# Context statistics in another stage, a maximum as a tree, and a reordered preparation

### Which function is being tuned?

```python
x = x + L0_xattn(layernorm(x), ctx)            # first cross-attention, 8 heads
x = x + L0_attn(layernorm(x))                  # 16 narrow heads
x = x + L0_ffn(layernorm(x))                   # 16 wide heads (64 features each), then 32 experts
x = x + L1_xattn(ctx, layernorm(x))            # second cross-attention, 2 heads
x = x + L1_attn(layernorm(x))
x = x + L1_ffn(layernorm(x))

def L1_xattn(x, latents, mask, ...):           # x is the context here
    xn, ln = layernorm(x), layernorm(latents)  # var over 96 features, + 1e-5
    q = ln @ Wq.T
    k, v = split(concat([xn @ Wkv.T, ln @ Wlkv.T], axis=1))
    attn = softmax(masked(rmsnorm(q) * SCALE @ rmsnorm(k).T))
    return (attn @ v) @ Wo.T + bo
```

### What does the change do?

It has four parts. The statistics leave the first cross-attention; the wide heads load the context again, into a buffer of their own, and VectorE makes the statistics of two batches in every turn, of the first batch between the two row sums and of the second ahead of the next turn's rotation. The powers on GpSimd leave the three later stages and are made in the wide heads, 26 columns a turn. In the second cross-attention the maximum over 14 tiles becomes a tree of four elementwise maxima instead of one and a reduction. Its preparation is reordered: GpSimd's fills wait for the normalized rows, the queries come before the latents' squares, and the products of queries through keys use two other banks and are copied by ScalarE alone.

```diff
-    STATS_AT = {9: (0, 5), 10: (5, 9), 12: (9, KT)}
...
             def dve_batch(dve, t, b, first_pair, follow):
...
-                    if k == 2:
-                        measure_context(dve, j)
-                    if k == 4:
-                        keep_variance(dve, j)
-                    if follow and k in STATS_AT:
-                        sum_context(dve, 1 - b, j + 1, *STATS_AT[k])
...
-                sum_context(dve, 0, 0, 0, KT)
                 by_pair(dve, dve_batch)
...
 def project_small_heads_stage(nc, m, name, w, rope, bias):
...
-                if rope:
-                    context_rstd(nc, m, pool, 0, 5)
...
-def wide_heads_stage(nc, m):
+def wide_heads_stage(nc, m, dram):
...
+        context, ctx6, ctx_mv = sb("context", [P, 2, KT, DC]), sb("ctx6", [P, KT, 6]), sb("ctx_mv", [P, KT, 2])
...
+            @block.sync
+            def _(sp):
...
+                sp.wait_ge(pads_set, 1)
+                for b in range(2):
+                    load(b, b)
+                with sp.Fori(1, PAIRS) as t:
+                    for b in range(2):
+                        sp.wait_ge(ctx_summed, 4 * t + 2 * b - 2)
+                        load(b, 2 * t + b)
...
+            def context_rstd(pool, t):
+
+                pool.wait_ge(ctx_measured, 4 * t + 4)
+                pool.sem_inc(m.turns_pool, 1)
+                cols = bass.ds(2 * KT * t, 2 * KT)
+                nc.gpsimd.tensor_tensor(m.ctx_rstd[:, cols], m.ctx_ve[:, cols], m.nhalf[:, 0:2 * KT], ALU.pow
+                                        ).then_inc(rstd_ready, 1)
+
             def pool_turn(pool, t, first):
                 for n in range(2):
                     rotate(pool, t + 1, n)
                 divide(pool, t, first)
+                if not first:
+                    context_rstd(pool, t - 1)
...
-            def softmax(dve, t):
-                for b in range(2):
-                    sm.less_max(dve, b, 2 * t + b, 4 + b)
-                for b in range(2):
-                    sm.sum(dve, b, 2 * t + b)
-
-            def dve_turn(dve, t, back, last):
+            def sum_context(dve, t, b):
+
+                ctx_loaded[b].wait(dve, 32 * t + 32)
+                if not (isinstance(t, int) and t == 0 and b == 0):
+                    dve.wait_ge(ctx_measured, 4 * t + 2 * b)
+                dve.sem_inc(m.turns_dve, 1)
+                for k in range(KT):
+                    ins = nc.vector.bn_stats(ctx6[:, k, :], context[:, b, k, :])
+                ins.then_inc(ctx_summed, 2)
+
+            def measure_context(dve, t, b):
+                dve.wait_ge(ctx_summed, 4 * t + 2 * b + 2)
+                dve.sem_inc(m.turns_dve, 1)
+                for k in range(KT):
+                    ins = nc.vector.bn_aggr(ctx_mv[:, k, :], ctx6[:, k, :])
+                ins.then_inc(ctx_measured, 1)
+                dve.wait_ge(ctx_measured, 4 * t + 2 * b + 1)
+                out = m.ctx_ve[:].rearrange("p (t b k) -> p t b k", b=2, k=KT)[:, bass.ds(t, 1), b, :]
+                nc.vector.tensor_scalar(out.rearrange("p o k -> p (o k)"), ctx_mv[:, :, 1], 1e-5, None, ALU.add
+                                        ).then_inc(ctx_measured, 1)
+
+            def dve_turn(dve, t, back, last, first=False):
                 if back:
                     attn_out(dve, t - 2)
+                if not first:
+                    sum_context(dve, t - 1, 1)
                 if not last:
                     for n in range(2):
                         rope(dve, t + 1, n, False)
-                softmax(dve, t)
+                for b in range(2):
+                    sm.less_max(dve, b, 2 * t + b, 4 + b)
+                if not first:
+                    measure_context(dve, t - 1, 1)
+                sm.sum(dve, 0, 2 * t)
+                sum_context(dve, t, 0)
+                sm.sum(dve, 1, 2 * t + 1)
+                measure_context(dve, t, 0)
...
                 dve_turn(dve, PAIRS - 1, True, True)
+                sum_context(dve, PAIRS - 1, 1)
+                measure_context(dve, PAIRS - 1, 1)
                 attn_out(dve, PAIRS - 2)
                 attn_out(dve, PAIRS - 1)
...
                 G.tensor_tensor(rstd[:], ve[:], m.nhalf[:, 0:PAIRS], ALU.pow).then_inc(rstd_ready.sem, 1)
+                rows_normed.wait(pool, PAIRS)
                 fill(qbd[:], 0.0, 5)
...
                 cols = slice(c * BANK, (c + 1) * BANK)
                 heads = qbd[:].rearrange("p b h i -> p (b h i)")[:, cols]
-                nc.tensor.matmul(ps[0:DC + 1, bank, :], WAkT[:], heads, start=True, stop=True).then_inc(u_made, 1)
-                if c >= 2:
-                    pe.wait_ge(ulat_copied, c - 1)
-                nc.tensor.matmul(ps[:, bank + 1, :], wlkT[:], heads, start=True, stop=True).then_inc(u_made, 1)
+                if c > 0:
+                    pe.wait_ge(u_copied, 2 * c - 1)
+                nc.tensor.matmul(ps[0:DC + 1, MB, :], WAkT[:], heads, start=True, stop=True).then_inc(u_made, 1)
+                if c > 0:
+                    pe.wait_ge(u_copied, 2 * c)
+                nc.tensor.matmul(ps[:, OB, :], wlkT[:], heads, start=True, stop=True).then_inc(u_made, 1)
...
             def take_max(dve, j):
                 dve.wait_ge(scaled, 3 * j + 3)
-                V.tensor_tensor(top[:], s[:, j % 2, 0:ALL // 2, :], s[:, j % 2, ALL // 2:ALL, :], ALU.max
-                                ).then_inc(pairs_ready, 1)
-                dve.wait_ge(pairs_ready, j + 1)
-                V.tensor_reduce(mx[:], top[:].rearrange("p k q -> p q k"), axis=AX.X, op=ALU.max
-                                ).then_inc(mx_ready, 1)
+                V.tensor_tensor(tops[:], s[:, j % 2, 0:7, :], s[:, j % 2, 7:14, :], ALU.max).then_inc(tops_ready, 1)
+                dve.wait_ge(tops_ready, 3 * j + 1)
+                V.tensor_tensor(tops[:, 0:3, :], tops[:, 0:3, :], tops[:, 3:6, :], ALU.max).then_inc(tops_ready, 1)
+                dve.wait_ge(tops_ready, 3 * j + 2)
+                V.tensor_tensor(tops[:, 0:2, :], tops[:, 0:2, :], tops[:, 2:7:4, :], ALU.max).then_inc(tops_ready, 1)
+                dve.wait_ge(tops_ready, 3 * j + 3)
+                V.tensor_tensor(mx[:], tops[:, 0, :], tops[:, 1, :], ALU.max).then_inc(mx_ready, 1)
...
-                dve.wait_ge(q_squared, 2)
-                chain.link(V.tensor_reduce(lat_n2[:].rearrange("p t h -> p (t h)"),
...
+                dve.wait_ge(q_squared, 2)
+                chain.link(V.tensor_reduce(lat_n2[:].rearrange("p t h -> p (t h)"),
...
                 for j in range(BATCHES + 1):
-                    if 0 < j < BATCHES:
+                    if j < BATCHES:
                         scale_scores(dve, j)
```

More of the change, by code:

```diff
@@ L186, in l0_stage @@
     ctxT_loaded = m.sem("l0_ctxT_loaded")
-    nat_loaded = [m.sem("l0_ctx_loaded_even"), m.sem("l0_ctx_loaded_odd")]
+    nat_loaded = [m.tally("ctx_loaded_even").sem, m.tally("ctx_loaded_odd").sem]
     ones_set = m.sem("l0_constants_set")
@@ L199, in l0_stage @@
     x_steps = m.sem("l0_x_steps")
-    ctx_summed, ctx_measured = m.sem("l0_ctx_summed"), m.sem("l0_ctx_measured")
-    STATS_AT = {9: (0, 5), 10: (5, 9), 12: (9, KT)}
     EVEN, ODD = (KT + 1) // 2, KT // 2
@@ L215, in l0_stage @@
         recip = sb("recip", [P, H])
-        ctx6, ctx_mv = sb("ctx6", [P, KT, 6]), sb("ctx_mv", [P, KT, 2])
         on = m.mq0[0:DC + 1]
@@ L261, in reload_nat @@
                     sp.wait_ge(nat_low, 2 * j - 2)
-                    sp.wait_ge(ctx_summed, 2 * j - 2)
                     load_nat(b, j)
@@ L610, in add_output @@
                                                    op0=ALU.mult, op1=ALU.add).then_inc(x_steps, 1)
[L612 to L633, removed]
             def dve_batch(dve, t, b, first_pair, follow):
@@ L690, in _ @@
                 split_T_high(dve, 1, 1)
-                sum_context(dve, 0, 0, 0, KT)
                 by_pair(dve, dve_batch)
-                dve.wait_ge(ctx_measured, 2 * BATCHES)
                 dve.wait_ge(rest_loaded, 16 * (len(m.loads) - m.n_first_loads))
@@ L706, in l0_stage @@
         m.tally("cross_" + n).close(count)
+    for n in ("even", "odd"):
+        m.tally("ctx_loaded_" + n).close(32 * PAIRS)
 HP = 8
[L712 to L718, removed]
 def project_small_heads_stage(nc, m, name, w, rope, bias):
@@ L1116, in _ @@
                 pool.wait_ge(rows_set, 3)
-                context_rstd(nc, m, pool, 5, 8)
-def wide_heads_stage(nc, m):
+def wide_heads_stage(nc, m, dram):
     ps = m.ps
@@ L1138, in wide_heads_stage @@
     bias_steps = m.sem("wide_bias_steps")
+    ctx_loaded = [m.tally("ctx_loaded_even"), m.tally("ctx_loaded_odd")]
+    pads_set, ctx_summed, ctx_measured = m.sem("wide_pads_set"), m.sem("ctx_summed"), m.sem("ctx_measured")
+    rstd_ready = m.sem("ctx_rstd_ready")
     with ExitStack() as ctx:
@@ L1147, in wide_heads_stage, with load @@
         oT = sb("oT", [P, HP, P])
+        context, ctx6, ctx_mv = sb("context", [P, 2, KT, DC]), sb("ctx6", [P, KT, 6]), sb("ctx_mv", [P, KT, 2])
         w = m.wq_c, m.wk_c
```

(77 more changed lines are left out.)

### What does the profiler show before the change?

The page is one execution under the profiler, slowest core; times in us unless marked ns, Lnnn a source line. Parts: engine busy times, 40 slices in busy tenths (PEclk is TensorE's granted clock), DMA queues, the critical chain, the costliest instruction groups (busy, mean ns, idle before and its releaser), DMA issues. The chain is left out here.

```text
span 1316.5 us, 21775 instructions
## 1 busy us (share of the span) xinstructions
PE 1120.9 (85%) x7039; PEld 880.2 (67%) x7059; DVE 846.4 (64%) x1937; ACT 567.0 (43%) x968; POOL 587.5 (45%) x449
## 2 busy tenths in 40 slices
PE   6998998999989677689886499978999867949998
PEld 4676766767667456356564399857999854737987
DVE  5689889779787477455542577768888844941122
ACT  3676766666666223133432144333444322403331
POOL 4477577567656362343332522175656504330110
PEclk9899999999999788699997599979999978958999
DMA  5153113112210000000000011172444200010110
GB/s 123 38 161 78 37 37 75 37 37 60 52 37 1 0 1 0 1 1 1 0 0 17 1 43 41 28 153 58 114 115 115 57 0 1 0 48 17 32 48 16
DMA packets 89760, 55.47 MB, mean 42 GB/s; under 512 B 65278, under 2 KB 84843, under 8 KB 89707
## 3 DMA queue, kind: packets, MB, share of 16 engines
q1 hardware_dynamic: 89706, 54.78, 17.3%
HBM read 54.03 MB, written 0.52 MB: 41 GB/s over the span
## 5 line engine op out<-in xcount | busy, mean ns | idle before, releaser
L520 POOL TENSOR_TENSOR l_probs_low<-l_probs,l_probs_high 128x512 fp32r<-128x512 f32 x96 | 124.5, 1297 | 156.6 <-ACT l_probs L479 156.6
L478 ACT ACTIVATE l_probs_high<-ps 128x512 fp32r<-128x512 f32 (+1 forms) x208 | 124.8, 600 | 113.0 <-PE ps L373 112.3
L2231 DVE SCALAR_TENSOR_TENSOR X<-ps,e_gate,X 128x128 f32<-128x128 f32 x328 | 88.5, 343 | 127.4 <-PE ps L2184 126.5
L590 DVE TENSOR_REDUCE l_mx<-ps 128x1 fp32r<-128x1602 f32 x64 | 116.5, 1821 | 41.7 <-PE ps L350 41.4
L2214 ACT ACTIVATE e_hid<-ps,e_b 128x1024 f32<-128x1024 f32 x68 | 75.9, 1117 | 122.3 <-PE ps L2174 122.3
L2184 PEld LDWEIGHTS ps<-e_w,e_hid 128*128 128x128 f32 x1088 | 125.5, 192 | 3.8 <-ACT e_hid L2214 1.9
L2184 PE MATMUL ps<-e_w,e_hid 128*128 128x128 f32 x1088 | 127.0, 276 | 0.0
L479 ACT ACTIVATE l_probs<-ps 128x512 f32<-128x512 f32 (+1 forms) x208 | 123.8, 595 | 0.0
L641 DVE TENSOR_TENSOR l_probs_low<-l_probs,l_probs_high 128x512 fp32r<-128x512 f32 (+1 forms) x112 | 100.1, 894 | 9.9 <-ACT l_probs L479 9.9
L1561 POOL TENSOR_TENSOR l_krec<-l_n,nhalf 128x26 f32<-128x26 f32 x16 | 71.6, 4477 | 69.5 <-DVE l_n L1856 69.3
L371 PE MATMUL ps<-l_u_high,l_ctxT_high 97*128 97x512 f32 (+1 forms) x208 | 91.1, 438 | 1.3 <-issue 0.8
(11 more groups left out here) (352 smaller groups left out, 2589.1 us busy)
## 6 DMA issues: line engine op xcount, KB each, us to landing
l_ctxT<-in_ctxT SPq DMA_DIRECT2D x32, 600.4 KB, 4.7
ctx_nat<-in_ctx SPq DMA_DIRECT2D x16, 576.0 KB
l_ctx<-in_ctx SPq DMA_DIRECT2D x16, 576.0 KB
e_w<-in_w SPq DMA_DIRECT2D x18, 256.0 KB, 3.0
e_w<-in_w SPq DMA_DIRECT2D x64, 64.0 KB, 1.8
X<-in_x SPq DMA_DIRECT2D x1, 512.0 KB, 4.0
wqC<-in_wqC SPq DMA_DIRECT2D x1, 512.0 KB
wkC<-in_wkC SPq DMA_DIRECT2D x1, 512.0 KB
```

The lines of the kernel that those rows point to most:

```text
L478: nc.scalar.activation(ph[0:r, s, :], score, ACT.Exp).then_inc(probs_high, 1)
L520: return nc.gpsimd.tensor_tensor(out, x, high, ALU.subtract)
L590: nc.vector.tensor_reduce(mx[:, b, r:r + 1], ps[:, MAXB:MAXB + 4, :].rearrange("p c n -> p (c n)")[:, 0:CTX + 1], axis=AX.X, op=ALU.max).t ...
L2231: nc.vector.scalar_tensor_tensor(out=m.X[:, tile, :], in0=ps[:, 4 + 2 * (i % 2) + tile // 4, (tile % 4) * P:(tile % 4 + 1) * P], scalar=ga ...
```

### What were the times without the change?

| | |
|---|---|
| profiled execution, time | 1318.32 us |
| its span | 1316.5 us |
| busy: PE, DVE, ACT, POOL | 1120.9, 846.4, 567.0, 587.5 us |
| mean granted clock of PE, share of full | 0.911 |
| first cross-attention: PE, DVE busy in 240 to 280 us | 37.91, 34.68 of 40 us |
| wide heads: PE, DVE, POOL busy in 640 to 660 us | 18.07, 12.00, 8.20 of 20 us |
| second cross-attention: PE, DVE busy in 960 to 980 us | 18.40, 16.96 of 20 us |
| PE waiting for the maximum over tiles, 900 to 1053 us | 10.6 us, 13 times |
| eight row normalizations in the second preparation (L1927) | 4.77 us |
| powers of the context variances on POOL (L716), three | 6.59 to 16.95 us each |

### What was expected?

TensorE was taken to set the pace in the first cross-attention, idle where VectorE falls behind. Gains of 20, 5 and 6 us minus 13 us given back made 18 us less: 1299 us, range 1284 to 1313.

### What happened to the run time?

New time over old: 1.0022, so close to no change.

After the change the kernel takes 1321.26 us (median of 20 runs, 1317.94 to 1326.13) against 1317.51 us before (20 runs). The ratio is 1.0022, with a 95% interval of 1.0012 to 1.0032. The forecast was 1299 us.

A forecast was written before the change was run, and what follows sets the result against it.

The forecast's parts named there:

- The statistics hold up the first cross-attention: First cross-attention: without the statistics VectorE catches up, and 20 of TensorE's 25.7 us of idle time go.
- The wide heads give back 13 us: Wide heads: added statistics push VectorE's subtraction of the maximum back, 1.5 us for each of seven turns, 3 us at the end.
- The copies of the variances might stand still in the wide heads: Wide heads, strongest way to the other side: VectorE needs some 23 us a turn, seven turns give back 35 us, time 1321 us.
- The tree replaces 1.70 us by about 1.3 us: Second cross-attention: three short maxima replace the reduction over seven tiles, for which TensorE waits; 5 us gained over 16 batches.
- The preparation gives 6 us: Second cross-attention's preparation: fills no longer run beside the normalization, queries no longer wait for the latents' squares; 6 us gained.

### Why was the prediction wrong?

The prediction was 1299 us, some 18 us faster, within 1284 to 1313; the kernel took 1321.26 us against 1317.51, a ratio of 1.0022 (1.0012 to 1.0032).

**The main cause is a collision of VectorE with GpSimd that the tree of maxima brought in.** In the second cross-attention, the last three maxima of the tree read two operands each from SBUF (the engines' on-chip memory), where the reduction that they replace read one, and they run beside GpSimd's multiplication of the context (2.3 us a batch). In 14 of the 16 batches one of them meets it and stands until it is over. The mean of the second maximum is 1464 ns and that of the fourth 1146 ns; with GpSimd's multiplication cut to 1 of 96 columns they take 576 and 292 ns, and the kernel takes 1282.85 us. With the old reduction put back instead, the kernel takes 1288.19 us. So the tree cost 33 us, where it was to give 5.

The Trainium skill says this on its page "SBUF — State Buffer", sections "Who interferes with whom" and "Summary: rules for kernel authors": a VectorE instruction with two SBUF inputs contends with a GpSimd instruction that reads SBUF, the second one to issue blocks fully, and a reduction on trn2 never contends. For the multiplication this case's trace agrees with both halves: 2.66 us for an operation of 0.56 us beside it, and 1.71 us for the reduction beside it, against a mean of 1685 ns in the kernel that multiplies 1 of 96 columns. For GpSimd's powers, which read SBUF too, it differs, as the last part shows, and there the measurement decides. No run here changed the number of SBUF operands alone: the runs show that the tree collides with the multiplication and the reduction does not.

Step by step:

- *The statistics hold up the first cross-attention, and taking them out gives 20 us.* Right in kind, too small in size. The stage became 26.7 us shorter. TensorE's waits for the maximum and the low half, 14.7 and 7.1 us from 60 to 400 us, fell to nothing and 2.4 us. The granted clock of that stretch rose too, from 0.97 to 1.00 of full, and I had not counted that. I had also read only one of the copies of the variances: all 16 took 35.0 us of VectorE's time there, 34.6 of it in the 14 copies that met GpSimd's subtractions. How much of the gain is theirs no run shows.
- *The wide heads give back 13 us, 1.5 us for each turn and 3 us at the end.* Wrong in the first part. A turn took 17.79 us with the statistics and 17.82 without: about 6.7 us of work (twice 2.17 us of sums, 0.97 us of aggregations and 0.2 us of copy, where I had estimated 7.3) went into VectorE's idle time. Its waits in the turn sum to 7.6 us before and 1.0 us after, so it started the next turn's maximum no later. Between the end of the first cross-attention and the norm behind the wide heads only 4.1 of the 26.7 us were given back. The lead was 24.7 us at the start of the wide heads, 28.7 us at the first maximum of the last turn and 22.6 us behind them: the turns gave nothing back, and the end some 6 us, where I had put 3. With the statistics and the powers moved and nothing else, the kernel took 1296.91 us against 1317.79: 20.9 us less, where this step and the one before it summed to 7.
- *The copies of the variances might stand still in the wide heads as they had before, and the time be 1321 us.* This was named as the strongest way to the other side. It did not come: they took 0.17 to 0.23 us. What they met of GpSimd there were its powers and the last 0.2 us of a multiplication, and not the subtractions that had held them before. The total of 1321 us came about, but by another way.
- *The tree replaces 1.70 us by about 1.3 us and gives 5 us.* This is the step that failed. The lengths were right for a VectorE that runs alone: 576, 425 and 292 ns, and with only 1 of 96 columns multiplied beside it the tree does gain (1282.85 us against 1286.59 with the old maximum, whose intervals just touch; in the traces the stage takes 213.0 instead of 218.9 us, that is 5.9 us). But I took them from their number of elements alone, without looking at what GpSimd does in the same microseconds and at where the operands lie. The evidence stood in the profile before: one copy of 13 elements of 4.09 us beside GpSimd's subtractions, and a comparison of 128x26 elements (L1856), with two operands from SBUF, that took 1.01 us at the one place where it met the multiplication, against about 0.19 us in the other 15 batches (timeline of before):

```profile
883.12 2.28 POOL L1568 TENSOR_TENSOR l_ctx<-l_ctx,ctx_rstd 128x1248 f32<-128x1248 f32 x1
...
884.44 1.01 DVE L1856 TENSOR_TENSOR l_n<-l_n,l_floor 128x26 f32<-128x26 f32 x1
```

- *The preparation gives 6 us.* Right in kind, somewhat small. With the statistics moved alone the kernel took 1296.91 us, with the new preparation added 1288.19 us: 8.7 us. The eight row normalizations went from 4.77 to 2.14 us once GpSimd's fills came behind them.

The loss is larger than the lengthened maxima, because it has a second part. The change and the kernel with the old maximum differ by 34.1 us in the stage (251.3 and 217.2 us). These are the groups of TensorE from 850 to 1075 us, of after (busy us, mean ns, then idle before):

```profile
L1638 PE MATMUL ps<-l_probs,l_ctx 128*97 128x128 f32 x390 | 57.7, 309 | 0.5 <-DVE X L1927 0.5
...
L1652 PE MATMUL ps<-ident,l_mx 128*128 128x128 f32 x16 | 5.5, 344 | 37.1 <-DVE l_mx L1905 37.1
```

And with the old maximum put back:

```profile
L1638 PE MATMUL ps<-l_probs,l_ctx 128*97 128x128 f32 x416 | 52.0, 277 | 3.4 <-ACT l_attn L1794 2.9 <-DVE X L1924 0.5
...
L1652 PE MATMUL ps<-ident,l_mx 128*128 128x128 f32 x16 | 5.2, 325 | 14.3 <-DVE l_mx L1901 14.3
```

The wait for the maximum grew from 14.3 to 37.1 us, 22.8 us more. The products behind it (L1638) became slower, by some 9 us as I estimate it from the two busy times; 26 of the 416 products of after lie behind the end of the window, and are allowed for. They were slower at a lower granted clock. The busy times by stretch of after, in one such batch (us, busy time of each engine, then the granted clock as a share of full, DMA share and GB/s):

```profile
975.50:978.30 2.80, 0.34 (x4) 0.13 (x2) 2.73 (x4) 0.00 (x0) 2.60 (x2) 1.00 0.01 3
978.30:981.50 3.20, 3.19 (x16) 3.20 (x17) 1.28 (x2) 0.00 (x0) 0.00 (x0) 0.53 0.00 0
```

TensorE did 0.34 us of work in 2.80 us, and in the 3.2 us that followed it was busy all the time at 0.53 of its clock, which is about the lower level of 1.2 GHz. Its 14 products took 3.17 us there against 1.69 us in the batch before. Over 150 us of the stage the granted clock is 0.99 with the old maximum, and 0.94 over 173 us with the tree. Not every such wait did this. Of the 13 waits of 2.4 to 2.6 us for the maximum in after, six were followed by three microseconds at 0.51 to 0.55, and seven by three at 1.00, in turn. With the old maximum, from the second batch on, 14 waits of 0.73 to 1.09 us and one of 2.63 us were all followed by 1.00; in the kernel before, the one wait of 2.63 us was followed by 0.53. So a lower clock came only behind the long waits, but what decides among them stays open, and no run here changed the clock alone.

### What carries over to other kernels?

Before an operation on VectorE is replaced by others with fewer elements, look at where its operands lie and what GpSimd does at that moment. A long reduction with one input can be cheaper than a short tree with two, if GpSimd multiplies or subtracts in SBUF beside it and TensorE waits for the result. Of the kernels with the whole multiplication, the one to keep is the one with the statistics moved, the new preparation and the old maximum: 1288.19 us, 0.977 of the time before. And when several parts are changed at once, read each stage's length by itself: here a gain of about 30 us and a loss of about 33 us looked like no change at all.

### What did the runs show of the hardware?

- GpSimd's operations are not alike in this. Operations of VectorE with two inputs from SBUF stood still beside its multiplication, but ran at full speed beside its powers: in the second preparation of after, a comparison of 128x26 elements took 0.19 us in the middle of a power of 2.91 us, and 1.61 us when it met the multiplication. The first maximum, also with two operands from SBUF, took 1.08 to 1.09 us in all 16 batches of after, as where it began at 961.35 us beside a power that ran from 958.00 to 962.48 us. These are the lines of the timeline:

```profile
848.86 2.91 POOL L1588 TENSOR_TENSOR l_q_rec<-l_ss,nhalf 128x16 f32<-128x16 f32 x1 [1.92 <-DVE l_ss L1957]
...
850.59 0.19 DVE L1877 TENSOR_TENSOR l_n<-l_n,l_floor 128x26 f32<-128x26 f32 x1
...
859.55 2.27 POOL L1585 TENSOR_TENSOR l_ctx<-l_ctx,ctx_rstd 128x1248 f32<-128x1248 f32 x1
...
860.26 1.61 DVE L1877 TENSOR_TENSOR l_n<-l_n,l_floor 128x26 f32<-128x26 f32 x1
```

- A wait of 2.5 us can cost TensorE about 1.5 us more behind it, as 14 products took 3.17 instead of 1.69 us after it. It happened in every second batch. The distances between neighbouring batches of after are 12.3 and 14.9 us in turn, the longer one behind the lower clock; with the old maximum they are 10.7 and 11.5 us.
- A short operation with one input from SBUF can be held as well, and through several of GpSimd's. In the kernel before, the 16 copies of 13 variances took 0.16 or 0.17 us where they met nothing on GpSimd (two), 1.25 or 1.26 us where they met one subtraction (eight) and 4.1 us where they met three in a row (six); each of the 14 ended within 0.05 us of a subtraction's end. The one from 224.50 us for 4.09 us came to its end at 228.59 us, right behind the last of these (timeline of before):

```profile
223.97 1.76 POOL L520 TENSOR_TENSOR l_u_low<-U,l_u_high 96x512 fp32r<-96x512 f32 x1
...
225.70 1.28 POOL L520 TENSOR_TENSOR l_probs_low<-l_probs,l_probs_high 128x512 fp32r<-128x512 f32 x1
...
226.94 1.62 POOL L520 TENSOR_TENSOR l_ctx_low<-ctx_nat,l_ctx_high 128x672 fp32r<-128x672 f32 x1
```
